# Weight splits without staging, shared products left in PSUM, and a new order of work around the expert loop

## The edit

- Each weight block lands in a buffer of its own (`wgu_r`, `wd_r`, `w1_r`, `area_r`), whose space is that of the low parts, so that the low part is taken in place; the queue has at most 8 blocks in flight and waits for the high part of the block 8 before, not for low parts. Which engine takes which low part, and where, is laid out anew.
- The product of the shared part is written back to its PSUM bank, and its high and low parts are read from there. `hs` is free once the product is made; the bank of the gate products is free after silu, that of the products after the low part.
- Four chunks of the second half (6 to 9) come before the expert loop, two after it; `shared_down(0)` comes in two pairs of token tiles between chunks 6, 7 and 8; the routing steps stand at other places among the chunks on TensorE, VectorE and ScalarE.
- After the loop the additions of `y` and the statistics of the next norm are ordered anew; the first layer ends with eight matmuls that compute nothing and then the transposes of the next norm. `x` and `out` have another layout in DRAM, and the constants of the norm are set by memset.

```diff
-AHEAD = 2
-WARM = (24, 7, 8)
+AHEAD = 4
+WARM = (24, 4, 8)
+NIN = 8
...
+        wgu_h, wd_h, w1_h, area_h = weights("h", FP32R, ctx)
+        with ExitStack() as raw_stack:
+            wgu_r, wd_r, w1_r, area_r = weights("r", FP32, raw_stack)
+        wgu_l, wd_l, w1_l, area_l = weights("l", FP32R, ctx)
...
-                        if q >= NST:
-                            wait_low(sp, q - NST)
-                        sp.dma_start(stage[q % NST][0:rows, 0:cols], flat(src)).then_inc(s_stage[q % NST], 16)
+                        if q >= NIN:
+                            sp.wait_ge(s_wh, q - NIN + 1)
+                        sp.dma_start(flat(raw), flat(src)).then_inc(s_in[q % NIN], 16)
...
                     def shared_mul(c):
-                            dve.tensor_tensor(hs[c % 2][:, :], hs[c % 2][:, :], bank[2 * (c % 2) + 1][:, :],
-                                              ALU.mult).then_inc(s_hm, 1)
+                        product = shared_product(c)
+                        dve.tensor_tensor(product, hs[c % 2][0:product.shape[0], :], product,
+                                          ALU.mult).then_inc(s_hm, 1)
...
                     def shared_up(c, between=None):
-                        if c >= 2:
-                            pe.wait_ge(s_hm, c - 1)
+                            if c >= 2 and g == 0 and (c - 2) % SC < SC - 1:
+                                pe.wait_ge(s_silu, c - 1)
+                            elif c >= 2:
+                                pe.wait_ge(s_hl, c - 1)
...
                     logits(0)
                     shared_up(0)
+                    shared_up(1)
                     norm_turn(pe, n, 1, (4, 5))
-                    shared_up(1)
+                    shared_up(2)
                     norm_wait(pe, n, 1)
                     logits(1)
-                    (transposes of the logits); shared_up(2); (ranks)
-                    for c in range(3, SC):
-                        shared_up(c)         # with the slots' tokens after c == 5
-                    shared_up(SC)
-                    shared_down(0)
-                    for c in range(SC + 1, SC + AHEAD):
-                        shared_up(c)
+                    shared_up(3, route_turn)
+                    shared_up(4)
+                    ranks()
+                    shared_up(5)
+                    shared_up(6)
+                    shared_down(0, 0)
+                    shared_up(7)
+                    slot_tokens()
+                    shared_down(0, 1)
+                    shared_up(8)
+                    shared_up(9)
...
-                    pe.wait_ge(s_hm, SC + AHEAD - 1)
+                    pe.wait_ge(s_silu, SC + AHEAD - 1)
                     tile_in(0, 0)
+                    pe.wait_ge(s_hl, SC + AHEAD - 1)
                     tile_in(1, 1)
-                    pe.wait_ge(s_hm, SC + AHEAD)
+                    pe.wait_ge(s_silu, SC + AHEAD)
                     if first:
-                        keep_warm(pe, 5, WARM[2])
...
                     for c in range(SC + AHEAD, 2 * SC):
                         shared_up(c)
                     pe.wait_ge(s_ye, NM)
-                    shared_down(1)
+                    for pair in range(2):
+                        shared_down(1, pair)
+                    if after:
+                        keep_warm(pe, 1, WARM[2])
+                        norm_turn(pe, after, 0, (4, 5))
```

More of the change, by code:

```diff
@@ L147, in macaron @@
         s_yst = [sem(f"s_yst{b}") for b in range(YR)]
+        s_in = [sem(f"s_in{b}") for b in range(NIN)]
+        in_uses = [0] * NIN
         QKV = 3 * KD * 2 * DH
         area = sbuf("area", [P, NST * STW])
-        area_h = sbuf("area_h", [P, 2 * NE * D], FP32R)
-        area_l = sbuf("area_l", [P, 2 * NE * D], FP32R)
         assert QKV + 2 * D <= NST * STW and QKV + 2 * TOK + 2 * D <= 2 * NE * D
@@ L184, in keep_warm, with norm_stat, norm_aggr @@
                           start=True, stop=True)
-        HT = NT // 2
         def norm_sems(tag):
             return {n: sem(f"{n}_{tag}") for n in ("stats", "mv", "rstd", "xn", "xt", "xth", "xtl")}
[L192 to L197, removed]
+        def norm_stat(dve, s, j):
+            dve.bn_stats(stats[:, j, :], x_res[:, j, :]).then_inc(s["stats"], 1)
+        def norm_aggr(dve, s, half):
             for j in range(half * HT, (half + 1) * HT):
@@ L200, in norm_stats @@
                 dve.bn_aggr(mv[:, j, :], stats[:, j, :]).then_inc(s["mv"], 1)
+        def norm_stats(dve, s, half):
+            for j in range(half * HT, (half + 1) * HT):
+                norm_stat(dve, s, j)
+            norm_aggr(dve, s, half)
         def norm_rstd(pool, s, half):
@@ L256, in ffn @@
                 w2_l = area_l[0:IC, :].rearrange("p (e c d) -> p e c d", e=NE, c=2)
-                stage = [area[:, b * STW:(b + 1) * STW] for b in range(NST)]
+                w2_r = area_r[0:IC, :].rearrange("p (e c d) -> p e c d", e=NE, c=2)
                 wg_tile = sb("wg_tile", [P, max(KD * P, TOP_K * NT * NM)])
@@ L367, in ffn @@
                 for e in range(NE):
-                    jobs.append((w2[:, e], w2_h[:, e], w2_l[:, e]))
-                by_pool = set(POOL_JOBS_FIRST + POOL_LATE if first else POOL_JOBS_SECOND)
+                    jobs.append((w2[:, e], w2_r[:, e], w2_h[:, e], w2_l[:, e]))
+                lows_pool = POOL_FIRST if first else POOL_SECOND
+                by_pool = {q for some in lows_pool.values() for q in some}
+                highs_at = HIGHS_FIRST if first else HIGHS_SECOND
+                lows_at = LOWS_FIRST if first else LOWS_SECOND
+                xn_out = XN_OUT_FIRST if first else XN_OUT_SECOND
                 def lows(q, pool_side):
@@ L387, in job_high, with shared_product @@
                 def job_high(act, q):
[L388 to L391, removed]
+                    _, raw, high, _ = jobs[q]
+                    act.wait_ge(s_in[q % NIN], 16 * (in_uses[q % NIN] + q // NIN + 1))
+                    act.activation(flat(high), flat(raw), ACT.Copy).then_inc(s_wh, 1)
                 def job_low(eng, q, done):
-                    _, high, low = jobs[q]
+                    _, raw, high, low = jobs[q]
                     eng.wait_ge(s_wh, q + 1)
-                    rows, cols = flat(high).shape
-                    eng.tensor_tensor(flat(low), stage[q % NST][0:rows, 0:cols], flat(high).bitcast(FP32),
-                                      ALU.subtract).then_inc(done, 1)
+                    eng.tensor_tensor(flat(low), flat(raw), flat(high).bitcast(FP32), ALU.subtract).then_inc(done, 1)
+                def shared_product(c):
+                    if c % SC < SC - 1:
+                        return bank[2 * (c % 2) + 1][:, :]
+                    return bank[2 * (c % 2)][0:LASTW, :]
                 def y_buf(j):
@@ L532, in _, with highs @@
                 def _(act):
+                    def highs(place):
+                        for q in highs_at.get(place, ()):
+                            job_high(act, q)
                     if first:
@@ L537, in _ @@
                         norm_high(act, n, 0, (0, 1))
-                        for q in before[1:]:
-                            job_high(act, q)
+                        highs("turn0")
                     def logits_out(half):
@@ L581, in _ @@
                     logits_out(0)
+                    highs("logits0")
                     shared_silu(0)
-                    for q in late_of[0]:
-                        job_high(act, q)
+                    highs("silu0")
+                    shared_silu(1)
+                    shared_high(0)
                     norm_high(act, n, 1, (4, 5))
-                    shared_high(0)
-                    shared_silu(1)
-                    logits_out(1)
[L589 to L597, removed]
-                    gate_exps()
[L599 to L607, removed]
+                    highs("turn1")
+                    shared_high(1)
+                    shared_silu(2)
+                    highs("silu2")
+                    shared_high(2)
+                    logits_out(1)
+                    highs("logits1")
+                    shared_silu(3)
+                    highs("silu3")
+                    shared_silu(4)
+                    shared_high(3)
+                    shared_high(4)
+                    shared_silu(5)
+                    highs("silu5")
+                    shared_high(5)
+                    highs("high5")
+                    gate_exps()
+                    shared_silu(6)
+                    highs("silu6")
+                    shared_silu(7)
+                    highs("silu7")
+                    shared_high(6)
+                    shared_high(7)
+                    shared_silu(8)
+                    shared_high(8)
+                    shared_silu(9)
+                    tile_high(0, 0)
+                    shared_high(9)
+                    tile_high(1, 1)
                     def inner_high(m, b):
@@ L769, in tokens, with gate_weights @@
```

(141 more changed lines are left out.)

205 lines of the change are left out of this document (88 added, 117 removed).

## The program it belongs to

```python
# feed-forward: a shared part of inner width 704, and 8 experts of inner width 176, 2 for each token
gu = x @ shared_gate_up_w.T;  g, u = jnp.split(gu, 2, axis=-1)
shared = jax.nn.sigmoid(x @ shared_gate_w.T) * (jax.nn.silu(g) * u @ shared_down_w.T)
probs = jax.nn.softmax(x @ gate_w.T)
top_w, top_i = jax.lax.top_k(probs, 2);  top_w /= top_w.sum(-1, keepdims=True)
combine = zeros((T, 8)).at[arange(T)[:, None], top_i].set(top_w)
he = silu(ge) * ue            # ge, ue of einsum('th,eih->tei', x, w1)
out = einsum('teh,te->th', einsum('tei,ehi->teh', he, w2), combine) + shared

x = x + 0.5 * ffn(layernorm(x))
x = x + attention(layernorm(x))
x = x + 0.5 * ffn(layernorm(x))
```

## Baseline

| | |
|---|---|
| time, median of 3 runs (lowest, highest) | 567.74 us (567.55, 569.43) |
| the profiled execution's own time | 569.66 us |
| its span in the profile | 567.9 us |
| TensorE matmul busy | 526.2 us (93%) |
| VectorE busy | 340.7 us (60%) |
| ScalarE busy | 275.3 us (48%) |
| GpSimd busy | 274.2 us (48%) |
| mean granted clock | 0.981 |

### One profiled run, no edit

How to read it: one execution, slowest core, us unless ns; L and a number is a source line. 1 busy time by engine, 2 the same in 40 slices (tenths; PEclk the granted TensorE clock), 3 DMA queues, 4 the chain that set the end, 5 groups by cost and what they waited for, 6 DMA issues and landing times. The chain is left out here.

```text
span 567.9 us, 10514 instructions
## 1 busy us (share of the span) xinstructions
PE 526.2 (93%) x3321; PEld 464.6 (82%) x3322; DVE 340.7 (60%) x821; ACT 275.3 (48%) x731; POOL 274.2 (48%) x362
## 2 busy tenths in 40 slices
PE   8865899998799999999999999999999887899997
PEld 4655799988688898988988988889888765799986
DVE  5799555539765554664655635646456778455537
ACT  3635555552365363552644625535456445255541
POOL 1448477770555265443643455435532243367740
PEclk9979899999999999999999999999999998999999
DMA  7433443333300201002001020020000320123344
GB/s 233 149 100 109 133 157 108 103 110 113 85 1 1 75 0 58 18 0 74 0 10 64 0 66 8 0 74 0 0 0 0 97 81 18 57 84 97 107 132 156
DMA packets 19913, 38.00 MB, mean 67 GB/s; under 512 B 2864, under 2 KB 11440, under 8 KB 19888
## 3 DMA queue, kind: packets, MB, share of 16 engines
q1 hardware_dynamic: 15472, 25.62, 14.6%
q0 software_dynamic: 4416, 12.06, 6.4%
HBM read 28.50 MB, written 9.18 MB: 66 GB/s over the span
## 5 line engine op out<-in xcount | busy, mean ns | idle before, releaser
L1267 POOL TENSOR_TENSOR s_a<-s_a,rr_a 128x128 f32<-128x128 f32 x64 | 25.6, 400 | 128.2 <-DVE rr_a L1363 128.2
L1303 ACT ACTIVATE s_a<-s_a,mn_a 128x128 f32<-128x128 f32 (+1 forms) x128 | 57.1, 448 | 27.7 <-DVE mn_a L1357 26.8
L508 POOL DMA_INDIRECT xn<-x_normed,tok_i_f x46 | 45.4, 987 | 27.2 <-PE bank L1024 11.8
L175 PE MATMUL bank<-xT_h,area_h 128*128 128x512 f32 x128 | 55.7, 435 | 3.0 <-PEq L1123 2.1
L1353 DVE SCALAR_TENSOR_TENSOR s_a<-bank,cst 128x384 f32<-128x384 f32 x64 | 35.4, 553 | 34.0 <-PE bank L1474 34.0
L1369 DVE SCALAR_TENSOR_TENSOR area_l<-bank,bias_a,area_h 128x256 fp32r<-128x256 f32 x64 | 30.9, 483 | 41.0 <-ACT area_h L1313 40.9
L1313 ACT ACTIVATE area_h<-bank,bias_a 128x256 fp32r<-128x256 f32 x64 | 30.2, 472 | 42.2 <-PE bank L1502 41.1
L176 PE MATMUL bank<-xT_l,area_h 128*128 128x512 f32 x128 | 50.6, 395 | 0.0
L177 PE MATMUL bank<-xT_h,area_l 128*128 128x512 f32 x128 | 50.5, 395 | 0.0
L1501 PE MATMUL bank<-pT_a,v_a 128*128 128x256 f32 x128 | 39.7, 392 | 4.6 <-ACT pT_a L1308 4.6
L1345 DVE TENSOR_SCALAR qk_a<-bank,bias_a 128x512 f32<-128x512 f32 x32 | 24.0, 751 | 31.3 <-PE bank L177 31.3
(11 more groups left out here) (176 smaller groups left out, 1679.4 us busy)
## 6 DMA issues: line engine op xcount, KB each, us to landing
area<-in_wqkv SPq DMA_DIRECT2D x8, 768.0 KB, 4.5
xn<-y_by_token SPq DMA_DIRECT2D x12, 256.0 KB, 3.2
area<-in_w SPq DMA_DIRECT2D x8, 352.0 KB
area<-in_w SPq DMA_DIRECT2D x16, 176.0 KB
x_normed<-xn SPq DMA_DIRECT2D x4, 512.0 KB, 3.5
area<-in_wo SPq DMA_DIRECT2D x8, 256.0 KB
x_res<-in_x_in SPq DMA_DIRECT2D x4, 256.0 KB, 3.8
area<-in_wgu SPq DMA_DIRECT2D x4, 256.0 KB
```

The source lines that it names most:

```text
L175: pe.matmul(psum, lhs[0], rhs[0], start=first, stop=False)
L508: pool.indirect_dma_start(xe[m % XR], None, xd, bass.IndirectOffsetOnAxis(ap=tok_i[:, m:m + 1], axis=0)).then_inc(s_xe[m % XR], 16)
L1303: act.activation(s[b][:, cols], s[b][:, cols], ACT.Exp, bias=mn[:, b, t:t + 1], scale=-1.0, accum_out=rs[:, b, t:t + 1]).then_inc(s_e, 1)
```

## Measured

Faster: a run takes 2.9% less time than it did.

The changed kernel takes 550.87 us (median of 10 runs, 548.75 to 554.20) against 567.65 us for the kernel before in the same session: 16.8 us less, a ratio of 0.9705 with a 95% interval of 0.9675 to 0.9735. The profiled execution took 554.54 us, its span is 552.7 us. Both traces are of executions slower than their kernel's median, this one by 3.7 us and that of the kernel before by 2.0 us, so the two spans differ by 15.2 us only.

A forecast was written before the change was run, and what follows sets the result against it. TensorE was taken to bound the kernel in the loops, VectorE to set the pace ahead of them. Gains of 2 + 3.5 us twice, 11 us, less about 1 us for held banks, gave 558 us, range 547 to 567 us.

The forecast's parts named there:

- VectorE sets the pace ahead of the loops: Ahead of both expert loops: VectorE busy 8.8 and 9.0 of 10 us; TensorE waits 7.2 us for routing, 5.2 for products.
- each stretch ahead of a loop wins back 7 to 8 us and ends 2 us earlier: Ahead of each expert loop: 7 to 8 us of idle time and slow clock regained, despite 5.5 us of added work.
- The reasons given for it: Ahead of each loop: silu waiting for the product only, routing between chunks, weights not waiting for low parts; 7 to 8 us.
- The weights that no longer wait for low parts, The silu that waits for the product only: Ahead of each loop: one of three reasons for winning back 7 to 8 us, given no size of its own.
- holding a bank until the low part is taken costs about 1 us: Shared products: their bank is held until their low part is taken, taking about 1 us off the 11 us gain.
- 3.5 us of the moved 5.5 us come through behind each loop: Behind each layer's expert loop: TensorE has 5.5 us less work, of which some 3.5 us shorten the time.
- the reads and additions set the end: Behind the loop: reading back 2 MB takes about 9 us, to 558, while TensorE worked to about 565.
- The way to the other side: Ahead of the loops: VectorE gets about 2.8 us more per layer, 5.5 us paid in full, about 572 us; slower 0.10.

## Looking back

### Why the prediction was right, and where its sizes were not

**The main cause.** The kernel became 16.8 us faster (567.65 to 550.87 us) because the expert loops start earlier, by 10.1 us in the first layer and 3.3 us in the second, with two more chunks of shared work done ahead of each. Of the parts of the change two were each shown to be needed by taking them out of the changed kernel. VectorE no longer stands still while GpSimd takes low parts of weights: with the three waits removed that hold GpSimd's low parts back, the kernel took 561.9 us, 11 us more. And TensorE has work for the time that VectorE still needs: with the two chunks put back behind the loop it took 560.8 us, 9.9 us more. The two losses together exceed 16.8 us, so they are not shares of a sum; without one of the two, most of what the other brings is lost. A third part, the shared products read from PSUM, was only tried alone, in the kernel before: it took 563.1 us, a ratio of 0.9925 (0.9893 to 0.9958). What the changed kernel would lose without it was not measured.

**That VectorE sets the pace ahead of the loops, and TensorE waits there.** Right: TensorE's waits for the routing and for `hs`, 7.2 and 5.2 us, are gone, and from 30 to 50 us it is busy without a gap at full clock, where before it worked 6.6 of the 10 us from 30 to 40 us at a mean of 0.66 of full speed.

**That each stretch ahead of a loop wins back 7 to 8 us and ends 2 us earlier.** This is the term that was mis-sized, and with it the whole sum, which came to a gain of about 10 us where 16.8 were measured. With the 5.4 us of added work the first layer won back 15.5 us (10.1 + 5.4), the second 8.7 us (3.3 + 5.4). The second layer is close to what was forecast; the first is twice as much. That the time still lay in the range is partly luck: without the three waits, which the prediction did not count, the kernel gained about 6 us (568.3 to 561.9 us) and not 10.

**The reasons given for it.** The prediction took VectorE's busy time ahead of the loops (8.8 of 10 us from 30 to 40 us) for work. In those 10 us it nearly was: about 1.2 us were standstill beside GpSimd's low parts. But from 20 to 30 us 4.5 us were, and from 40 to 60 us 6.9: routing steps of 64 elements recorded at 1.34 to 1.85 us that take 0.22 undisturbed, two low parts of products of 2.2 us instead of 0.68, and one low part of a weight block of 4.14 us that otherwise takes 0.88. Over the whole way to the first loop it adds up to about 13.5 us before and 6.4 us after. That GpSimd's low parts were placed behind the routing and the slot work was in the diff and was not given a term; it was worth 11 us. The weights that no longer wait for low parts were given as a reason for the gain; put alone into the kernel before they made it 3 us slower (570.9 against 568.3 us, ratio 1.0054, interval 1.0023 to 1.0085), with the first loop at 70.9 us as before. The silu that waits for the product only came with the products in PSUM, with the 563.1 us above. How that splits between the earlier silu and low parts that no longer stand still (2.26 us at most before, 0.69 after) was not measured.

**That holding a bank until the low part is taken costs about 1 us.** About right as a cost: TensorE waits 1.3 and 1.2 us for it in the whole changed kernel, less than the 5.2 us for `hs` that it replaces. What it adds to the time by itself was not measured.

**That 3.5 us of the moved 5.5 us come through behind each loop.** In the second layer 2.5 us did (22.4 to 19.9 us from the end of the loop to the end of the span). In the first layer nothing did in the trace of the changed kernel: from the first chunk behind the loop to the first attention scores it is 32.9 us before and 33.0 after. The cause there is TensorE's clock. The stretches with attention's first projections (width, then busy us and instructions of TensorE, its weight loads, VectorE, ScalarE, GpSimd; granted clock, DMA share, GB/s) are, in the kernel after,

```profile
130.00:135.00 5.00, 2.04 (x15) 1.71 (x13) 3.70 (x10) 1.09 (x2) 0.00 (x0) 0.86 0.01 2
135.00:140.00 5.00, 4.78 (x12) 3.20 (x10) 1.15 (x9) 0.69 (x1) 3.52 (x4) 0.50 0.59 184
```

and in the kernel before

```profile
140.00:145.00 5.00, 2.94 (x25) 2.60 (x23) 4.31 (x11) 1.08 (x2) 0.00 (x0) 1.00 0.01 2
145.00:150.00 5.00, 4.08 (x16) 3.01 (x17) 3.57 (x12) 0.69 (x1) 3.09 (x4) 1.00 0.72 164
```

After a stretch in which it was busy 2.04 of 5 us, TensorE needed 4.78 us for 12 matmuls at a granted clock of 0.50, the lower of its two levels (1.2 of 2.4 GHz). The kernel with the three waits removed does the same work behind this loop, and in its trace the clock stayed at full speed there:

```profile
135.00:140.00 5.00, 2.91 (x24) 2.35 (x22) 4.85 (x13) 1.09 (x2) 1.00 (x1) 1.00 0.00 2
140.00:145.00 5.00, 3.01 (x12) 2.17 (x12) 3.28 (x13) 0.69 (x1) 1.85 (x3) 1.00 0.38 105
```

There the same part took 29.5 us, so 3.4 us came through, which is what was forecast. The size of 3.5 us was thus right at full clock. The reason given for it, that the reads and additions set the end and hold back the rest, was not what was measured. With the two chunks put back behind the second loop the end lasts 25.3 us instead of 19.9, so the two are worth their full 5.4 us there. The rest of the new order costs the difference, as 25.3 against the 22.4 us of the kernel before, with the same four chunks, shows. And what the forecast left out is that TensorE, with less to do behind the loop, can lose it again to the clock. Judged by the mean clock, not every execution of the changed kernel loses it: that clock was 0.982 in the profiled one at 552.7 us and 0.994 in one at 546.8 us, so the median loses less by it than this trace shows.

**The way to the other side.** That VectorE would be too full for two chunks more and the time would be 572 us did not come about. Over the whole way to the first loop VectorE was less full than its busy time said. The danger was real all the same: with GpSimd's low parts not held back, the same four chunks ahead of the loops gave only those 6 us.

### What to carry to other kernels

Before an engine is called full, compare each instruction's duration with the shortest of its line and shape: one that is five times longer than its twin is waiting, not working, and the busy share hides it. Where GpSimd helps with elementwise work, place it by what VectorE runs at that time, not by when its input is there, and check the whole stretch, since a wait at one place only moved the meeting a few steps on (567.3 us, no gain in the median). A busy engine beside a waiting one is worth a second look after a change too: here the largest wait left, 4.1 us ahead of the first loop, stands behind another such meeting. Move work into a gap and shorten the chain that makes the gap together; here the changed kernel without one of the two gave up 10 to 11 us of a gain of 17. And look at the clock before a trace is compared with another: between two traces with the same code behind the first loop it made 3.5 us.

### What the runs showed of the hardware that was not expected

- One VectorE instruction can stand still over several GpSimd instructions in a row. A low part of 704 columns, 0.88 us otherwise, took 6.65 us and began before the first of four GpSimd low parts, whose last ended 0.7 us before it; it did not get in between them. A step of 23 elements took 4.22 us beside three.
- Not only instructions with two inputs in SBUF are held: a cast of 16 elements took 1.39 us and a tensor_scalar of 16 elements 1.59 us beside GpSimd's low parts, 0.17 us otherwise. The Trainium skill (page "SBUF — State Buffer", section "Who interferes with whom") names copy, cast and tensor_scalar as able to take the shared pair of ports when their operands meet certain conditions, and says that tensor_reduce never contends on this chip. The traces agree with both: no reduction in any of the eight took over 0.01 us more than the shortest of its shape.
- VectorE instructions with an operand in PSUM were not held: the 24 low parts of products took 0.668 to 0.694 us, and in none of the eight traces did an instruction that reads PSUM take over 0.04 us more than the shortest of its shape.
